# Routing multiplies y unsplit in f32, two blocks of the contraction at a time on the two halves of TensorE's columns

### Which function is being tuned?

```python
y = einsum('bct,bcd->bdt', x, W[condition])     # conditioning, 64x64 per item
xf = y.reshape(-1, 1024)                        # 8192 rows
scores = xf @ Wr.T                              # routing, 64 experts
top_vals, top_idx = top_k(scores, 16)
G = zeros.at[rows, top_idx].set(softmax(top_vals))
h = einsum('nd,krd->nkr', xf, A)                # up, rank 16 each
out = x + 2.0 * einsum('nkr,kdr->nd', h * G[:, :, None], B)   # down
```

### Which lines change?

The router's weights are kept unsplit in f32 (64 columns for each block c). A routing call makes two f32 matmuls in place of four fp32r ones: block c = 2*pair goes to the first 64 output partitions of the bank, block 2*pair + 1 to the other 64, and the addition of the halves that was there already sums them. Routing waits for y in f32 and no longer for its split. The second group's y is no longer split, and `tmp_hl` is gone; what overwrites a block of y waits until routing has read it.

```diff
@@ -82,13 +82,11 @@
             with ExitStack() as r_ctx:
                 wr_stage = sb(r_ctx, "wr_stage", [P, D])
             out_t = sb(u_ctx, "out_t", [P, HK, G])
-            with ExitStack() as t_ctx:
-                tmp_hl = sb(t_ctx, "tmp_hl", [P, 2, 2, BANK], F32R)
             out_u = sb(u_ctx, "out_u", [P, HK, G])
             with ExitStack() as k_ctx:
                 b32 = sb(k_ctx, "b32", [P, 2, D])
             x_in = sb(u_ctx, "x_in", [P, 2, TILES, 2 * P])
-            wr_t = sb(u_ctx, "wr_t", [P, DC, P], F32R)
+            wr_t = sb(u_ctx, "wr_t", [P, DC, P])
             w_pair = sb(u_ctx, "w_pair", [P, 2, TILES, C])
             sg0 = sb(u_ctx, "sg0", [P, BANK])
             with ExitStack() as o_ctx:
@@ -130,8 +128,7 @@
         cond_next = [sem(f"cond_next{i}") for i in range(2)]
         wr_landed = sem("wr_landed")
         wr_ps = sem("wr_ps")
-        wr_hid = sem("wr_hid")
-        wr_lod = sem("wr_lod")
+        wr_out = sem("wr_out")
         a_landed = [sem(f"a_landed{m}") for m in range(MC)]
         a_ps = sem("a_ps")
         a_out = [sem(f"a_out{half}") for half in range(2)]
@@ -241,8 +238,8 @@
 
         def batch_split(r, k):
 
-            gi, pair = BATCH[r][k]
-            return slot(PROD * r + pair // 2, pair % 2) if gi == 0 else tmp_hl
+            pair = BATCH[r][k][1]
+            return slot(PROD * r + pair // 2, pair % 2)
 
         def conditioned(i):
 
@@ -551,11 +548,11 @@
 
         @block.scalar
         def _(act):
-            def router_hi(i):
+            def router_out(i):
                 act.wait_ge(wr_ps, i + 1)
                 nc.scalar.activation(wr_t[:, i * JB:(i + 1) * JB, 0:K],
                                      bank_a[:, i, :].rearrange("p (j q) -> p j q", j=JB)[:, :, 0:K],
-                                     ACT.Copy).then_inc(wr_hid, 1)
+                                     ACT.Copy).then_inc(wr_out, 1)
 
             def a_evict(m):
 
@@ -584,19 +581,16 @@
 
                     act.wait_ge(s_made, 8 * r)
                     act.wait_ge(op_lod, 10 * r)
+                    act.wait_ge(y_used, STEPS8 * r)
                 block_ = batch_block(r, k)
                 for i in range(2):
                     last = nc.scalar.activation(by_item(block_[:, i, :]), conditioned(i), ACT.Copy)
                 last.then_inc(y_kept, 1)
                 gi, pair = BATCH[r][k]
-                if gi == 0:
-                    if r > 0 and pair in (0, 2):
-                        act.wait_ge(m_ps, HK * (PROD * r + pair // 2 - 1))
-                elif pair == 0:
-                    if r > 0:
-                        act.wait_ge(hu_stored, 16 * r)
-                else:
-                    act.wait_ge(y_used, STEPS8 * r + BATCH[r].index((1, pair - 1)) + 1)
+                if gi == 1:
+                    return
+                if r > 0 and pair in (0, 2):
+                    act.wait_ge(m_ps, HK * (PROD * r + pair // 2 - 1))
                 act.wait_ge(y_kept, n + 1)
                 nc.scalar.activation(batch_split(r, k)[:, 0, :, :], block_, ACT.Copy).then_inc(y_hid, 1)
 
@@ -681,7 +675,7 @@
             act.wait_ge(cond_in, 16)
             load_cond_weights(act, 0, 0, range(TILES // 2, TILES))
             for i in range(2):
-                router_hi(i)
+                router_out(i)
             for m in range(4):
                 a_evict(m)
             weights_hi(0, 0)
@@ -743,13 +737,6 @@
 
         @block.vector
         def _(dve):
-            def router_lo(i):
-                dve.wait_ge(wr_hid, i + 1)
-                cs = slice(i * JB, (i + 1) * JB)
-                nc.vector.tensor_tensor(wr_t[:, cs, K:2 * K],
-                                        bank_a[:, i, :].rearrange("p (j q) -> p j q", j=JB)[:, :, K:2 * K],
-                                        wr_t[:, cs, 0:K].bitcast(F32), ALU.subtract).then_inc(wr_lod, 1)
-
             def a_evict(m):
 
                 dve.wait_ge(a_ps, 2 * m + 2)
@@ -758,7 +745,10 @@
                                       ).then_inc(a_out[1], 1)
 
             def batch_lo(r, k):
-                dve.wait_ge(y_hid, STEPS8 * r + k + 1)
+                gi, pair = BATCH[r][k]
+                if gi == 1:
+                    return
+                dve.wait_ge(y_hid, 4 * r + pair + 1)
                 to = batch_split(r, k)
                 nc.vector.tensor_tensor(to[:, 1, :, :], batch_block(r, k), to[:, 0, :, :].bitcast(F32),
                                         ALU.subtract).then_inc(y_lod, 1)
@@ -821,7 +811,10 @@
                 else:
                     dve.wait_ge(s_made, 8 * q + S_STEP[j, half] - 1)
 
-                    dve.wait_ge(y_lod, n + BATCH[q].index({S3: (1, half), S2: (0, half), S4: (0, 2 + half)}[j]) + 1)
+                    gi, pair = {S3: (1, half), S2: (0, half), S4: (0, 2 + half)}[j]
+                    dve.wait_ge(y_used, n + BATCH[q].index((gi, pair)) + 1)
+                    if gi == 0:
+                        dve.wait_ge(y_lod, 4 * q + pair + 1)
                 nc.vector.tensor_tensor(halves(dst, half), halves(a, half), halves(b, half), how).then_inc(s_made, 1)
 
             def up_lo(p, half):
@@ -931,8 +924,6 @@
                 nc.vector.tensor_tensor(io[q % IOS][:, tile, ds], chain_of(q, j), io[q % IOS][:, tile, ds],
                                         ALU.add).then_inc(o_done, 1)
 
-            for i in range(2):
-                router_lo(i)
             for m in range(4):
                 a_evict(m)
             batch_lo(0, 0)
@@ -1070,7 +1061,7 @@
             def turn_a(m):
                 pe.wait_ge(a_landed[m], 16)
                 if m == 1:
-                    pe.wait_ge(wr_lod, 2)
+                    pe.wait_ge(wr_out, 2)
                 for half in range(2):
                     if m >= 2:
                         pe.wait_ge(a_out[half], m - 1)
@@ -1124,17 +1115,15 @@
                 last.then_inc(y_ps, 1)
 
             def route(r, k):
+
                 gi, pair = BATCH[r][k]
-                pe.wait_ge(y_lod, STEPS8 * r + k + 1)
+                pe.wait_ge(y_kept, STEPS8 * r + k + 1)
                 if pair == 0 and r > 0:
 
                     pe.wait_ge(bt_out, 2 * r + 1 + gi)
-                hl = batch_split(r, k)
                 for i in range(2):
-                    c = 2 * pair + i
-                    nc.tensor.matmul(bank_bc[:, 2 + gi, :], wr_t[:, c, :], hl[:, 0, i, :], start=(c == 0), stop=False)
-                    last = nc.tensor.matmul(bank_bc[:, 2 + gi, :], wr_t[:, c, :], hl[:, 1, i, :], start=False,
-                                            stop=(c == DC - 1))
+                    last = nc.tensor.matmul(bank_bc[i * K:(i + 1) * K, 2 + gi, :], wr_t[:, 2 * pair + i, 0:K],
+                                            batch_block(r, k)[:, i, :], start=(pair == 0), stop=(pair == 3))
                 last.then_inc(y_used, 1)
 
             def scores_by_rows(r, gi):
@@ -1175,7 +1164,7 @@
                 for c in range(HK):
                     if m == 0 and c % 2 == 0:
                         if j < 2:
-                            pe.wait_ge(y_lod, STEPS8 * q + BATCH[q].index((0, 2 * j + c // 2)) + 1)
+                            pe.wait_ge(y_lod, 4 * q + 2 * j + c // 2 + 1)
                         else:
                             pe.wait_ge(op_lod, split_at(p) + c // 2 + 1)
                     o = slot(p, c // 2)
```

### Where does the old version spend its time?

The page is one execution under the profiler, slowest core; times in us unless marked ns, Lnnn a source line. Parts: engine busy times, 40 slices in busy tenths (PEclk is TensorE's granted clock), DMA queues, the critical chain, the costliest instruction groups (busy, mean ns, idle before and its releaser), DMA issues.

```text
span 1430.0 us, 25015 instructions
## 1 busy us (share of the span) xinstructions
PE 1400.1 (98%) x9960; PEld 1147.2 (80%) x9960; DVE 896.9 (63%) x1468; ACT 495.9 (35%) x705; POOL 77.6 (5%) x134
## 2 busy tenths in 40 slices
PE   6899999999999999999999999999999999999999
PEld 5678887888888888888888778888888888888887
DVE  4595472652844736628439877777767677777674
ACT  4454435435334344263354422222222222222211
POOL 2210200102002002011000000000000000000000
PEclk9999999999999999999999999999999999999999
DMA  7214235215333152251345866666566666666661
GB/s 235 91 45 161 77 132 172 80 63 174 105 131 107 67 163 83 104 189 63 106 154 206 300 217 226 228 226 224 212 211 224 220 222 231 221 227 215 210 220 59
DMA packets 157682, 235.99 MB, mean 165 GB/s; under 512 B 9982, under 2 KB 120446, under 8 KB 156030
## 3 DMA queue, kind: packets, MB, share of 16 engines
q1 hardware_dynamic: 153118, 231.31, 46.8%
q0 software_dynamic: 3840, 1.97, 0.5%
q10 hardware_dynamic: 608, 1.11, 0.2%
HBM read 156.76 MB, written 77.59 MB: 164 GB/s over the span
## 4 chain that ended last, share of the span: by engine, by line
PE 95%; DVE 1%; DMA 1%; issue 1%; ACT 1%; SPq 1%; DVEq 0%
PE chain_a L1222 24%; PE bank_a L1183 24%; PE bank_bc L1183 18%; PE chain_c L1222 12%; PE chain_b L1222 6%; PE bank_bc L1121 5%; PE bank_bc L1135 3%; PE bank_bc L1136 2%; DMA w_f<-in_L_ffn_A 1%; PE bank_bc L1097 1%; PE bank_bc L1143 0%; DVE b L825 0%; PE bank_a L1079 0%; ACT w L625 0%; PE bank_bc L1194 0%
## 5 line engine op out<-in xcount | busy, mean ns | idle before, releaser
L1222 PE MATMUL chain_a<-w,op 128*128 128x512 f32 x1536 | 365.8, 390 | 3.9 <-issue 3.9
L1183 PE MATMUL bank_a<-slot,w 128*128 128x512 f32 x1536 | 366.2, 392 | 1.3 <-DVE slot L763 1.1
L1222 PEld LDWEIGHTS chain_a<-w,op 128*128 128x128 f32 x1536 | 289.3, 188 | 64.8 <-issue 4.7
L1183 PEld LDWEIGHTS bank_a<-slot,w 128*128 128x128 f32 x1536 | 286.1, 188 | 64.3 <-DVE slot L830 3.5
L1183 PE MATMUL bank_bc<-slot,w 128*128 128x512 f32 x1152 | 271.8, 393 | 5.3 <-DVE rows L775 4.7
L1183 PEld LDWEIGHTS bank_bc<-slot,w 128*128 128x128 f32 x1152 | 216.1, 189 | 50.9 <-DVE rows L775 5.1
L1222 PE MATMUL chain_c<-w,op 128*128 128x512 f32 x768 | 184.5, 389 | 0.0
L1222 PEld LDWEIGHTS chain_c<-w,op 128*128 128x128 f32 x768 | 144.2, 188 | 29.9
L931 DVE TENSOR_TENSOR io<-chain_a,io 128x512 f32<-128x512 f32 x128 | 88.3, 689 | 121.4 <-PE chain_a L1222 121.4
L677 ACT ACTIVATE op<-p 128x512 fp32r<-128x512 f32 x96 | 57.1, 627 | 301.0 <-DVE p L894 238.4
L677 ACT ACTIVATE op<-s 128x512 fp32r<-128x512 f32 x128 | 80.6, 632 | 148.8 <-PE chain_a L1222 72.1
(11 more groups left out here) (78 smaller groups left out, 1116.7 us busy)
## 6 DMA issues: line engine op xcount, KB each, us to landing
x_in<-in_x SPq DMA_DIRECT2D x64, 512.0 KB, 4.2
p<-h_dram SPq DMA_DIRECT2D x32, 1024.0 KB, 7.8
gt<-g_dram SPq DMA_DIRECT2D x256, 128.0 KB
io<-in_x SPq DMA_DIRECT2D x32, 1024.0 KB, 5.3
out<-io SPq DMA_DIRECT2D x31, 1024.0 KB, 3.9
h_dram<-out_t SPq DMA_DIRECT2D x96, 256.0 KB, 2.1
h_dram<-out_u SPq DMA_DIRECT2D x8, 1024.0 KB, 5.0
b_stage<-in_L_ffn_B SPq DMA_DIRECT2D x8, 512.0 KB, 4.1
```

Source lines behind the costliest of these rows:

```text
L1183: last = nc.tensor.matmul(up_bank(j, m), w7[j][:, a, c, m * P:(m + 1) * P], o[:, b, c % 2, :], start=(first and c == 0 and i == 0), stop=( ...
L1222: last = nc.tensor.matmul(chain_of(q, j), o[:, a, kt, :], w[:, b, kt, :], start=(first and kt == 0 and i == 0), stop=(kt == HK - 1 and i = ...
```

### What were the times without the change?

| | |
|---|---|
| time, median of 3 | 1431.87 us (1430.52 to 1432.41) |
| the profiled execution | 1431.66 us, span 1430.0 us |
| granted TensorE clock | 0.995 of full speed |
| TensorE matmul busy | 1400.1 us (98%) |
| TensorE weight loads busy | 1147.2 us (80%) |
| VectorE busy | 896.9 us (63%) |
| ScalarE busy | 495.9 us (35%) |
| chain that ended last, by engine | PE 95%, DVE 1%, DMA 1%, ACT 1% |

### What happened to the run time?

Change in run time: +0.58%.

| | before | after |
|---|---|---|
| median, runs side by side | 1430.78 us | 1438.46 us |
| range | 1428.34 to 1432.41 us | 1436.37 to 1441.28 us |
| profiled execution | 1431.66 us | 1439.39 us |
| its span | 1430.0 us | 1437.7 us |
| TensorE matmul busy | 1400.1 us | 1407.9 us |

The ratio is 1.0058, 95% interval 1.0041 to 1.0074: the kernel became about 8 us slower. 40 us of VectorE's work and 33 us of ScalarE's went away, and TensorE, whose stream sets the end, has 7.8 us more busy time.

The account below looks back on a forecast made before the run. TensorE, busy 98% of the span, was taken to bound the kernel. Routing -1 us and the start -3 us summed to -4 us, giving 1428.0 us, range 1420.0 to 1446.0.

Parts of the forecast that it names:

- f32 at the price of the old four matmuls, the two halves side by side, 0.83 us of streaming: Routing call: a 512-column f32 record takes about 0.41 us; two per matmul, both halves overlapping, 0.83 us.
- The strongest rival: Routing: one half's second record delays the other's first, 0.4 us more per call, 1454 us; chance of slower overall 0.25.
- A call of 1.03 us, hence no change from 1.04 us: Routing call behind conditioning on TensorE: 1.04 us before, near 1.03 us after; routing between -6 and +6 us, likeliest -1.
- entering and leaving: Routing call on TensorE: about 0.2 us added to 0.83 us of streaming for going into and out of the new shape.
- The start gains 3 us: Kernel start: TensorE's 1.6 us wait for the score copy goes, plus 1 to 2 us ahead of the first product.

### Why was the prediction wrong?

The forecast was a gain of 4 us, 1428.0 us (range 1420.0 to 1446.0); measured was a loss of 7.7 us, 1438.46 against 1430.78 us.

**The cause.** The change puts a third array shape between conditioning (64x64 quarters) and the up products (128x128): 128x64 halves. TensorE loses time when it goes from another shape to the full one: the first full-width matmul starts late and its weights are not loaded ahead (behind a routing call the weight load stood idle for 0.81 us and began only with the product). Before, this was paid once behind each conditioning, within the routing call, which was itself of full width. After, the halves are entered from conditioning at a cost of their own (0.48 us from the first records to the next in place of 0.43), and the return to full width is paid behind them, by the product. With one f32 matmul of full width in each call, which streams as many columns but leaves out half of the contraction, the kernel took 1425.28 us, 13.2 us less than the changed one: 0.21 us for each of the 64 calls. With half of the columns left idle in three calls of four, so that in those calls the same work is gone but the shape stays, it took 1437.97 us, within noise of the changed one. With the calls in pairs, so that 28 of the extra changes of shape fell away and all of the work stayed, it took 1432.73 us. The three together settle the cause as the shape, not the arithmetic.

The Trainium skill, TensorEngine Tiling (Array Packing), section Tiling Modes, says that changing the tiling mode, not merely the tile, drains TensorE. The traces agree: behind the last f32 record of a call the next matmul started 0.52 us later, where a record streams for 0.43 us (the step between records where two calls stand back to back), and the one after it 0.34 us later, where 0.23 us is the usual step. (The trace shows an f32 matmul of 512 columns as two records.)

**Point by point.**

- *f32 at the price of the old four matmuls, the two halves side by side, 0.83 us of streaming: right, the size partly by luck.* Two records of 0.43 us are 0.86 us. The forecast took 0.41 us for a record from four transposes behind a conditioning call, timed from their first start to the start of the product behind them. That span holds a slow first step behind the change of shape (0.16 us) and a last one recorded as only 0.03 us, which nearly cancel; the steps in the middle are 0.11 us for 128 columns, hence 0.43 to 0.44 us for 512. With two records or with four the call and the way out took 1.01 us. The strongest rival, that the second record of one half holds back the other half (1454 us), did not come.
- *A call of 1.03 us, hence no change from 1.04 us: right as a number, wrong as a comparison, and this is the step that failed.* It measured a call from its first matmul to the start of the product. Before, these 1.04 us already held the return to full width (the call's first matmul took 0.34 us in place of 0.23). After, 1.01 us does not hold all of it: the product behind it then takes 2.98 us instead of 2.82. So 0.2 us for "entering and leaving" covered what is seen within the call, and the rest, 0.16 us, was left out. From conditioning to conditioning a stretch with one call and one product went from 4.94 to 5.08 us. With the f32 matmul at full width it took 4.88 us: the streaming saves 0.06 us, and the shape costs 0.20 us.
- *The term so missed:* forecast for routing was -1 us in all; seven rounds of eight calls cost 1.1 us more each, 7.6 us. Of the eight calls five have a product behind them and lost 0.14 us each; two have four transposes behind them and lost 0.03 us. One stands alone between two full-width products, where there was no change of shape at all before, and there the loss was largest, 0.34 us.
- *The start gains 3 us: right in kind, its size open.* The 1.6 us for which TensorE waited for ScalarE's copy of the scores went away, and the 4.7 us for which it waited for VectorE's score rows stayed at 4.5 us. The first up product began 0.8 us earlier (36.59 against 37.36 us), where 1 to 2 us were forecast, and the first uninterrupted 48-matmul product came 1.9 us earlier (110.44 against 112.36 us). In the runs with half of the columns idle and with the calls in pairs, where TensorE's waits for the first loads of A were shorter (3.6 and 3.2 us against 5.4 us), the latter came 3.2 and 3.0 us earlier.
- *VectorE and ScalarE, 40 and 33 us less work:* worth nothing beyond that start, for TensorE was not waiting for them.
- *What the change did not cause:* 2.0 us of the profiled 7.7 us arose at the beginning of the down stage, from a longer wait for loads and from a lower granted clock over the 24 matmuls behind the next one (8.54 us at 0.64 of full speed, against 7.30 us at 0.76). Both differ between profiles: with the calls in pairs the same 24 matmuls took 5.71 us at 1.00.

### What carries over to other kernels?

Price a matmul in another array shape from the last instruction before it to well behind the first one after it, not by its own rows: the cost of the return stands in the rows of an unchanged instruction. Count how often TensorE changes shape along its program, and put calls of one shape together. Here that made up for the loss but did not turn it into a gain: with the calls in pairs the ratio to the kernel before was 1.0015 (0.9999 to 1.0030). If an f32 matmul can be given the full width, it goes over into fp32r matmuls without a gap; here the full width was reached only by leaving out half of the contraction.

### What did the runs show of the hardware?

- Two f32 matmuls of 64 output columns on the two halves overlap fully: four records took 1.08 us, two took 1.07 us.
- Behind a change to full width the pace comes back only gradually: of the 0.16 us that the product lost, 0.11 us lay before its second matmul and the other 0.05 us was spread over the following ten, most of them at 0.23 to 0.24 us a step in place of 0.227. Four f32 transposes behind the same call lost only 0.06 us, in the first step (0.16 us in place of 0.11).
- f32 records in the full shape cost no such change: with the call on all 128 columns 0.66 us passed from its last record to the product's second matmul, which is 0.43 us for the record and 0.23 for the product's first matmul.
- The granted clock behind one and the same wait of TensorE, 3.05 us at the beginning of the down stage, was not the same in every execution: in four of the five profiled ones it fell to the lower of its two levels (1.2 GHz) for part of the 24 matmuls behind the wait, which took 7.30 to 8.54 us, and in the fifth it stayed at 2.4 GHz and they took 5.71 us.
